# Gated cross-attention and block-quantised MLP: projT laid out by chunks, x loaded by batches, row sums on TensorE, and one residual path

## What was changed

x is loaded with one DMA for each batch, and the order of the loads is another. projT is [P, NC, HT, DC], so that the piece which one accumulating DMA writes is contiguous in a partition; fcabs keeps its shape over the same memory. `sum_rows` on GpSimd is gone: TensorE multiplies projT by minus the identity and adds its 16 tiles up in a PSUM bank (`block_sums`), and VectorE copies that to wsum (`weight_sums`). `result`, `add_result` and y are gone: VectorE makes all eight residuals. `add_bias(0)` is issued last on GpSimd. The orders of TensorE, ScalarE and VectorE are new in many places, and WARM is 64.

```diff
-WARM = 56
+WARM = 64
...
-TURNS = [("xn", 0), ("xn", 1), ("xn", 2), ("xn", 3), ("xn", 4), ("xn", 5), ("fc", 0), ("xn", 6), ("xn", 7),
-         ("fc", 1), ("fc", 2), ("fc", 3), ("fc", 4), ("fc", 5), ("fc", 6), ("fc", 7), ("fc", 8), ("fc", 9),
+TURNS = [("xn", 0), ("xn", 1), ("fc", 0), ("fc", 1), ("xn", 2), ("xn", 3), ("xn", 4), ("xn", 5), ("xn", 6),
+         ("fc", 2), ("xn", 7), ("fc", 3), ("fc", 4), ("fc", 5), ("fc", 6), ("fc", 7), ("fc", 8), ("fc", 9),
          ("fc", 10), ("fc", 11), ("fc", 12), ("fc", 13), ("fc", 14), ("fc", 15)]
...
-        projT = sb("projT", [P, HT, D], BF16)
-        fcabs = projT
+        projT = sb("projT", [P, NC, HT, DC], BF16)
+        fcabs = sb_over("fcabs", [P, HT, D], BF16, "projT")
...
-        psums = sb_over("psums", [P, HT // 2, D], BF16, "x2n")
-        y = sb_over("y", [P, GT, D], F32, "xqT")
...
-        sums_done, total_done, wsum_ready = [sem(f"sums_done{h}") for h in range(2)], sem("total_done"), sem("wsum_ready")
+        sums_ready, wsum_ready = sem("sums_ready"), sem("wsum_ready")
...
+        def per_row(scales):
+
+            return scales.rearrange("p (c d) -> p c d", d=DC).unsqueeze(2).broadcast_to([P, 2, HT, DC])
+
...
-            def load_x(m):
-                sp.dma_start(x[:, m, :], x_dram[m // MB, :, m % MB, :]).then_inc(x_in[m], 16)
+            def load_x(b):
+                sp.dma_start(x[:, MB * b:MB * (b + 1), :], x_dram[b]).then_inc(x_in[b], 16)
...
             def store(m):
-                if m < GT:
-                    sp.wait_ge(y_added[m], 16)
-                else:
-                    sp.wait_ge(y_vector, m - GT + 1)
+                sp.wait_ge(y_vector, m + 1)
                 sp.dma_start(out_dram[m // MB, :, m % MB, :], x[:, m, :]).then_inc(y_out[m], 16)
 
+            load_x(0)
+            load_fc(0)
             load_cols(0)
-            load_x(0)
-            load_x(5)
+            load_x(1)
             load_rows(0)
-            load_x(1)
+            load_x(2)
             load_x(3)
-            load_x(2)
-            load_fc(0)
-            load_x(4)
+            load_fc(1)
+            load_fc_bias()
+            load_cols(1)
             load_rows(1)
-            load_x(6)
-            load_fc(1)
+            load_fc(2)
+            load_cols(2)
             load_fc(3)
-            load_x(7)
-            load_fc(2)
-            load_cols(1)
-            load_cols(2)
             load_cols(3)
+            load_fc(4)
+            load_proj(0)
             load_rows(2)
-            load_fc_bias()
-            load_fc(4)
+            load_proj(1)
+            load_proj(2)
+            load_rows(3)
             load_proj(3)
-            load_proj(0)
-            load_rows(3)
-            load_proj(1)
+            turn_x(0)
+            turn_x(1)
             load_proj_bias()
-            load_proj(2)
-            turn_x(1)
-            turn_x(0)
             turn_x(2)
             turn_x(3)
-            store(0)
             store(1)
             store(2)
             store(3)
             store(4)
+            store(0)
             store(5)
             store(6)
             store(7)
...
             def add_proj(c):
 
                 pool.wait_ge(pfill_done, c // 2 + 1)
-                pool.dma_start(projT[:, :, DC * c:DC * (c + 1)], proj_raw[c], accum_op=ALU.add).then_inc(psum_in[c // 2], 16)
-
-            def sum_rows(half, n):
-
-                cut, at = HT >> (n + 1), slice(2 * DC * half, 2 * DC * (half + 1))
...
-                    nc.gpsimd.tensor_tensor(psums[:, :, at], projT[:, :cut, at], projT[:, cut:, at],
-                                            ALU.add).then_inc(sums_done[half], 1)
-                    return
-                pool.wait_ge(sums_done[half], n)
-                if n < PROJ_CUTS - 1:
-                    nc.gpsimd.tensor_tensor(psums[:, :cut, at], psums[:, :cut, at], psums[:, cut:2 * cut, at],
-                                            ALU.add).then_inc(sums_done[half], 1)
-                    return
-                nc.gpsimd.tensor_tensor(wsum[:, at], psums[:, 0, at], psums[:, 1, at], ALU.add).then_inc(total_done, 1)
-                pool.wait_ge(total_done, half + 1)
-                nc.gpsimd.tensor_scalar(wsum[:, at], wsum[:, at], -1.0, 0.0, ALU.mult, ALU.add).then_inc(wsum_ready, 1)
+                pool.dma_start(projT[:, c], proj_raw[c], accum_op=ALU.add).then_inc(psum_in[c // 2], 16)
...
-            def add_result(m):
-
-                pool.wait_ge(y_scalar, m + 1)
-                if m == 0:
-                    pool.wait_ge(bias_in, 32)
-                pool.dma_start(x[:, m, :], y[:, m, :], accum_op=ALU.add).then_inc(y_added[m], 16)
...
-            add_proj(0)
             add_proj(1)
             gate_bias()
-            add_bias(0)
+            add_proj(0)
             add_bias(1)
+            add_proj(2)
             add_proj(3)
-            add_proj(2)
-            sum_rows(0, 0)
-            sum_rows(0, 1)
-            sum_rows(0, 2)
-            sum_rows(0, 3)
             add_hidden(1)
             add_hidden(2)
-            sum_rows(1, 0)
             add_hidden(3)
-            sum_rows(1, 1)
-            sum_rows(1, 2)
-            sum_rows(1, 3)
-            add_result(0)
-            add_result(1)
-            add_result(2)
-            add_result(3)
+            add_bias(0)
...
+            def block_sums():
+
+                pe.wait_ge(proj_ready, 2)
+                pe.wait_ge(x2_ready, MT)
+                for t in range(HT):
+                    mm = pe.matmul(ps_o[:, GT - 1, :], minus16[:], projT[:, :, t, :], start=(t == 0), stop=(t == HT - 1))
+                mm.then_inc(sums_ready, 1)
+
             def take_off_shift(g, m):
 
-                pe.wait_ge(wsum_ready, 2)
+                pe.wait_ge(wsum_ready, 1)
                 if g == 1:
...
+                if g == 0 and n == 0 and m == GT - 1:
+                    pe.wait_ge(wsum_ready, 1)
...
-                    mm = pe.matmul(result_bank(GT * g + m), hq[g][:, t, m * P:(m + 1) * P], projT[:, t, :],
+                    mm = pe.matmul(result_bank(GT * g + m), hq[g][:, t, m * P:(m + 1) * P], projT[:, :, t, :],
...
             turn("xn", 0)
+            spread_gates()
             turn("xn", 1)
-            spread_gates()
             scores(0, 0)
             scores(0, 1)
+            turn("fc", 0)
+            turn("fc", 1)
             turn("xn", 2)
+            mix(0)
             turn("xn", 3)
-            mix(0)
+            mix(1)
             turn("xn", 4)
-            mix(1)
             scores(1, 0)
+            scores(1, 1)
             turn("xn", 5)
-            scores(1, 1)
-            turn("fc", 0)
+            turn("xn", 6)
             mix(2)
+            turn("fc", 2)
+            turn("xn", 7)
             mix(3)
             scores(2, 0)
...
-            turn("fc", 4)
-            mix(5)
             turn("fc", 5)
             turn("fc", 6)
-            mix(6)
             turn("fc", 7)
-            mix(7)
+            mix(4)
             turn("fc", 8)
             turn("fc", 9)
-            fc(0, 0)
+            mix(5)
             turn("fc", 10)
-            fc(0, 1)
             turn("fc", 11)
             turn("fc", 12)
             turn("fc", 13)
+            mix(6)
+            mix(7)
             turn("fc", 14)
             turn("fc", 15)
+            fc(0, 0)
+            fc(0, 1)
             fc(0, 2)
             fc(0, 3)
             fc(0, 4)
@@ -577,60 +544,61 @@
...
             fc(1, 15)
+            block_sums()
+            project(0, 0, 2)
+            project(0, 1, 2)
             project(0, 0, 0)
-            project(0, 0, 2)
-            project(0, 0, 3)
             project(0, 0, 1)
             project(0, 1, 0)
-            project(0, 1, 1)
-            project(0, 1, 2)
+            project(0, 0, 3)
             project(0, 1, 3)
             project(0, 2, 2)
             project(0, 2, 3)
+            project(0, 2, 0)
+            project(0, 1, 1)
+            take_off_shift(0, 0)
+            project(0, 2, 1)
...
-            project(0, 3, 1)
-            project(0, 3, 2)
-            take_off_shift(1, 0)
-            take_off_shift(1, 3)
-            take_off_shift(1, 2)
-            project(1, 0, 0)
             project(1, 0, 2)
-            project(1, 1, 0)
-            project(1, 1, 2)
-            take_off_shift(1, 1)
             project(1, 0, 1)
             project(1, 0, 3)
-            project(0, 3, 3)
-            project(1, 1, 3)
+            project(0, 3, 0)
+            project(1, 1, 0)
             project(1, 1, 1)
+            project(1, 2, 1)
+            project(1, 1, 2)
...
-            project(1, 6, 1)
-            project(1, 5, 2)
+            project(1, 3, 3)
+            project(1, 6, 2)
+            project(0, 3, 3)
             project(1, 6, 0)
+            project(1, 4, 3)
             project(1, 7, 0)
-            project(1, 3, 3)
             project(1, 7, 1)
-            project(1, 6, 2)
-            project(1, 4, 3)
+            project(1, 5, 3)
```

(249 more changed lines are left out.)

3 lines of the change are left out of this document (removed).

## The computation

```python
# x (32, 256, 512), ctx (32, 256, 512)
h = einsum('eth,efh->etf', layernorm(x), ctx); g = gelu_tanh(h)
x = x + tanh(g_xattn) * einsum('etf,efh->eth', g, ctx)
# block_quant: blocks of 32 along K share the exponent of their largest magnitude, 3 mantissa bits
h = gelu(block_quant(layernorm(x)) @ block_quant(w_fc).T + b_fc)        # 512 -> 2048
x = x + tanh(g_ffn) * (block_quant(h) @ block_quant(w_proj).T + b_proj)  # 2048 -> 512
```

## Where the time went without the edit

| | before |
|---|---|
| median of 3 runs | 157.43 us (156.63 to 157.94) |
| the profiled execution | 156.69 us, span of its slowest core 154.9 us |
| spans of the 8 cores | 152.2 to 154.9 us |
| TensorE matmuls / weight loads, busy | 118.3 us (76%) / 72.1 us (47%) |
| VectorE, busy | 105.9 us (68%) |
| ScalarE, busy | 81.1 us (52%) |
| GpSimd, busy | 52.2 us (34%) |
| DMA | 25.03 MB in 19597 packets, 13316 of them under 512 B |
| DMAs of GpSimd's queue (software_dynamic) | 10320 packets, 6.82 MB, 42.4% of 16 engines' span |
| DMAs of the other engines' queues (hardware_dynamic) | 9264 packets, 18.10 MB, 40.8% |

### Its profile

One profiled execution on the slowest core, in us unless ns is written; L12 is line 12 of the kernel. 1 busy time (PEld: TensorE's weight loads), 2 busy tenths in 40 slices (PEclk: granted clock), 3 DMA queues, 4 the chain that ended last, 5 costly groups with the idle time before them and its releaser, 6 DMA issues.

```text
span 154.9 us, 1833 instructions; the slowest of 8 cores (152.2 to 154.9 us)
## 1 busy us (share of the span) xinstructions
PE 118.3 (76%) x655; PEld 72.1 (47%) x658; DVE 105.9 (68%) x169; ACT 81.1 (52%) x108; POOL 52.2 (34%) x61
## 2 busy tenths in 40 slices
PE   5805998079999999999899300009999997999990
PEld 5803983068588677778344000003444442444440
DVE  1117930791398969999999289911949997999441
ACT  3401337150978899989899700405689287330000
POOL 1012600330030004059920579930045995242000
PEclk9975599957999999999999985555999999999999
DMA  4999999999997515001999999999969672099333
GB/s 134 126 316 312 268 308 363 344 296 332 353 280 236 197 40 102 0 6 10 80 81 97 144 179 185 159 85 97 89 64 142 86 102 38 0 157 252 133 135 138
DMA packets 19597, 25.03 MB, mean 162 GB/s; under 512 B 13316, under 2 KB 13316, under 8 KB 18692
## 3 DMA queue, kind: packets, MB, share of 16 engines
q0 software_dynamic: 10320, 6.82, 42.4%
q1 hardware_dynamic: 9264, 18.10, 40.8%
q10 hardware_dynamic: 4, 0.00, 0.0%
HBM read 14.95 MB, written 2.10 MB: 110 GB/s over the span
## 4 chain that ended last, share of the span: by engine, by line
PE 30%; DMA 30%; DVE 19%; POOL 9%; SPq 6%; issue 3%; POOLq 0%; DVEq 0%
DMA projT<-proj_tail 16%; DMA ctx<-cols_dram 13%; PE ps_h L442 8%; PE ps_h L499 5%; PE ps_o L458 5%; PE ps_t L499 4%; POOL psums L325 4%; SPq L210 3%; DVE pabs L928 3%; PE ps_o L499 3%; POOL psums L330 2%; DVE xmax L870 2%; SPq L220 2%; DVE projT L949 2%; DVE xq L888 2%
## 5 line engine op out<-in xcount | busy, mean ns | idle before, releaser
L475 PE MATMUL ps_h<-xqT,fcT 128*128 128x512 bf16 x64 | 17.0, 410 | 17.8 <-issue 17.8
L685 ACT ACTIVATE habs<-hid 128x1024 bf16<-128x1024 bf16 x16 | 16.7, 1063 | 13.3 <-DVE hmax L970 9.8
L442 PE MATMUL ps_h<-norm,ctx 128*128 128x256 f32 (+1 forms) x80 | 19.1, 406 | 5.4 <-DMA ctx<-cols_dram 5.4
L442 PEld LDWEIGHTS ps_h<-norm,ctx 128*128 128x128 f32 x80 | 16.0, 244 | 8.2 <-issue 6.6
L475 PEld LDWEIGHTS ps_h<-xqT,fcT 128*128 128x128 bf16 x64 | 6.4, 103 | 26.1 <-issue 20.0
L828 DVE BATCH_NORM_STATS2 bn<-x 128x6 f32<-128x512 f32 x8 | 5.3, 688 | 16.2 <-DMA x<-x_dram 16.2
L475 PE MATMUL ps_t<-xqT,fcT 128*128 128x512 bf16 x64 | 15.7, 389 | 0.8 <-ACT fcT L649 0.8
L458 PE MATMUL ps_o<-ctx,act 128*128 128x512 f32 x32 | 15.2, 604 | 0.0
L675 ACT ACTIVATE hid<-ps_h,fc_bias 128x512 f32<-128x512 f32 x16 | 10.6, 692 | 8.6 <-PE ps_h L475 8.6
L422 PE MATMUL ps_t<-eye,fc_raw 128*128 128x128 f32 x64 | 15.0, 278 | 0.1
L499 PE MATMUL ps_o<-projT,hq 128*128 128x512 bf16 x62 | 14.2, 379 | 0.1
(11 more groups left out here) (90 smaller groups left out, 237.8 us busy)
## 6 DMA issues: line engine op xcount, KB each, us to landing
fc_raw<-w_fc_dram SPq DMA_DIRECT2D x3, 1024.0 KB, 20.0
ctx<-cols_dram SPq DMA_DIRECT2D x4, 512.0 KB, 21.4
x<-x_dram SPq DMA_DIRECT2D x8, 256.0 KB, 9.3
ctx<-rows_dram SPq DMA_DIRECT2D x4, 512.0 KB, 17.2
proj_tail<-w_proj_dram SPq DMA_DIRECT2D x2, 1024.0 KB, 25.0
proj_front<-w_proj_dram SPq DMA_DIRECT2D x2, 1024.0 KB, 23.6
x<-proj_bias POOLq DMA_DIRECT2D x2, 1024.0 KB, 23.8
out_dram<-x SPq DMA_DIRECT2D x8, 256.0 KB, 2.1
```

Source lines behind the costliest of these rows:

```text
L442: mm = pe.matmul(ps_h[:, b % RING, c * S + tokens.start:c * S + tokens.stop], cols[:, b, k, c * P:(c + 1) * P], xnT[:, b % RING, k, tokens ...
L475: mm = pe.matmul(hidden_bank(t), fcT[:, t, k, :], xqT[:, GT * g:GT * (g + 1), k, :], start=(k == 0), stop=(k == KT - 1))
L685: nc.scalar.activation(habs[:, c % RING, 2 * k:2 * k + 2, :], upper(hid[g][:, t:t + 2, :]), ACT.Abs).then_inc(habs_ready, 1)
```

## Measured

The edit cost 11.1% of the run time.

| | before | changed |
|---|---|---|
| median | 157.03 us of 4 runs (156.22 to 157.94) | 174.66 us of 4 runs (173.53 to 175.25) |
| ratio, 95% interval | | 1.111 (1.100 to 1.122) |
| spans by core, profiled execution | 152.2 to 154.9 us | cores 0, 1, 4, 5: 163.6 to 171.7 us; cores 2, 3, 6, 7: 130.6 to 134.6 us |
| mean granted clock of these cores | 0.875 to 0.900 | 0.772 to 0.789; 0.949 to 0.960 |
| the same two kernels, measured again later | 155.4 to 156.5 us in the 4 of 11 runs without a core at 0.81; median span of the cores at full clock 152.9 us | 136.01 us of 6 runs (135.17 to 137.41), ratio 0.870 (0.865 to 0.875) |

The forecast was 146.5 us (140 to 153), faster; on record is 174.66 us, slower.

The account below looks back on a forecast made before the run. The kernel was taken as bound by its DMA queues, not an engine. Transposes -12.5, front -1, sums +3.5 give -10 us, perhaps 1 us more without row-sum stalls, about -11: 146.5 us, range 140 to 153 us.

Parts of the forecast that it names:

- The front: Up to the first MLP layer: earlier cols of batch 1 gain only 1 us, since turns and mixes keep TensorE busy.
- the fourth batch's tokens ready at 82 us: Ahead of the second group's first layer: the token tile is ready at about 82 us, against 86 us before.
- projT's adds land in 6 to 10 us: Accumulating DMAs into projT: with contiguous chunks the four land in 6 to 10 us, against 25.2 us (front ones 14.8).
- The transposes land with them: Before the second group's first layer: transposes land 8 to 10 us after the tokens, so it starts 12 to 13 us earlier.
- The sums on TensorE: From the second group's first layer to the end, TensorE nearly full: 16 added sum matmuls cost 3.5 us.
- The strongest way to end slower: VectorE waits for sums, second group's rounding starts 4 us late, transposes stay slow: 161 us; chance of slower 0.04.

## Afterwards

### Why the prediction was wrong

**The measured outcome, its main cause.** The changed kernel took 174.66 us because, in all four recorded executions, one or two of the chip's pairs of cores (0 and 1, 4 and 5, 6 and 7) ran at a low granted TensorE clock and their last transposing DMAs landed late. In the traced execution that clock was 0.8125, between the two usual levels of 1.2 and 2.4 GHz, from 14 or 15 us on whenever TensorE was busy. Over the four executions it was 14 cores with spans of 163.6 to 173.5 us, against 130.6 to 134.6 us for the 18 others. The slowest core at the low grant and a full-clock core of the same execution differ by 41 us: 10 us up to the end of the first group's first layer (80.3 against 70.1 us), 21 us in TensorE's idle stretch ahead of the second group's (29.4 against 8.3 us), 10 us from there to the end (62.1 against 52.2 us). Counted along what the last layer waits for, the rounding of the fourth batch ends 6.5 us later (74.4 against 68.0 us), its transposing DMA lets the second group's layer begin 35.2 instead of 10.4 us after that, and the rest takes 10 us more. So some 16 us are the lower clock, and 25 us are the last transposing DMAs that landed late. The last projT adds landed late with them: 31.2 us where a full-clock core had 9.8 us, with the DMA engines counted as busy at 33 GB/s.

**The change does not by itself bring the low grant.** The changed kernel, untouched, measured again later (the repeat) took 136.0 us (ratio 0.870) with no core at the low grant in six executions, while the kernel before had pairs at it on that chip in 7 of 11, on another chip in 6 of 7, and on a third in none of 7. Beside the recorded executions of the changed kernel it had none in four (156.2 to 157.9 us), so both orders occur. Its cost for the kernel before was some 11 us (medians of 163.8 against 152.9 us). What picks a pair, and on which day and chip, stays open: a dense start, which the recorded traces suggested (the full-clock pairs each had one core that paused 1.8 or 2.5 us ahead of its first scores and fell to the lower level), was contradicted by the repeat. The variants with a longer pause there or without the warming matmuls had no low grant either, but the changed kernel was not measured on their chip, so they show nothing on it.

The Trainium skill, "TensorE: Matmul & The Clock Gate", in Part 1 on the clock gate, "Seeing it yourself", tells of a peak-current limiter that holds a die of four cores at 13/16 of the clock once three of its cores run dense matmuls. The level, 0.8125, agrees with this trace. The extent does not: the grant took pairs (cores 4 and 5 with 6 and 7 at 1.0), and all eight cores ran dense matmuls at a grant of 1.0 for 47 us and more in the repeat; here the measurement decides.

**The late landing stays open in its cause.** It was traced on the four low-grant cores of one recorded execution; the other ten have spans of the same length (164.6 to 173.5 us), and no other run shows it. Moving the bias add and projT's last adds behind the transposes gave two low-grant pairs at 142 us, 12 us above the rest, thus without it; but the low-grant pairs of the kernel with the old load order (9 us above the rest) and those of the kernel before with projT's new layout (10 to 12 us) lacked it too, with the accumulating DMAs in place. Only one pair of the last was traced (idle stretches of 11.6 and 11.9 us), the others are judged by their spans. So neither the low grant nor the neighbourhood of those DMAs is enough for it.

**Taken at full clock, the direction was right and the size was not.** The slowest core of the repeat against that of the kernel before: the first group's layer ends at 72.4 instead of 86.6 us (14.2 us less), the idle stretch is 10.2 instead of 17.9 us (7.7 us less), and from the second group's layer to the end it takes 53.0 instead of 50.3 us (2.7 us more). That is 19.2 us, and the spans are 135.6 and 154.9 us; the forecast had 11 us.

- *The front, all up to the first MLP layer, gives 1 us, since TensorE is kept busy by turns and mixes.* This step failed by 13 us. The forecast also had the fourth batch's tokens ready at 82 us, 4 us sooner than before, with no reason given; they were at 70.3 us. The kernel before was not kept busy: from 10 to 30 us TensorE worked 13.6 of 20 us, at a granted clock of 0.74 on average, because each pause took it to the lower level. With the loads alone put back in their old order the full-clock cores took 139.8 instead of 132.9 us, and on the slowest core the layer ended at 77.4 instead of 72.4 us, so 5 to 7 of the 14 us are the order of the loads; the rest came with the new orders of the engines and was not taken apart.
- *projT's adds land in 6 to 10 us.* Right in the repeat, with 7.6 and 9.6 us; with the layout alone it was 8.2 and 15.4 us.
- *The transposes land with them, and that is worth 12.5 us.* Wrong. With the layout alone TensorE's idle stretch was 16.7 us, against 17.9 us, and the full-clock cores gained 2.7 us. The transposes' 256-byte packets go about one to one with the other queue's packets, so what counts is how many packets stand beside them and how long each takes: 643 of them against 636 packets of a bias add in 8 us. The Trainium skill states turns by packet between the queues of a DMA engine in "DMA: Bandwidth & Descriptors", "Queues, rings and completion order"; the counts of this trace agree with that. What set the landing was the bias add: with it moved behind the transposes the idle stretch fell from 10.2 to 2.3 us and the time to 131.2 us; with only projT's last adds moved, which are issued when the transposes are nearly through, it was 8.7 us and 134.2 us. The change as made had already taken one of the two bias adds away from there.
- *The sums on TensorE cost 3.5 us.* Right: 3.45 us for 16 matmuls.
- *The strongest way to end slower: VectorE stops in order for the sums, and the second group's rounding comes late.* It did not happen: TensorE shows no wait of note after the second layer's start in the repeat, whose remainder is longer by 2.7 us, less than the sums themselves. The way in which it did end slower, a lower clock and late transposing DMAs on some cores, was not in the forecast at all; nothing in the rows of the kernel before showed it.

### What to carry to other kernels

When a time is that of the slowest of eight cores, read spans and granted clock core by core before any line: 131 and 172 us from one program in one execution are two different questions, and repeat both kernels on another chip before the change is blamed. When a short-packet DMA waits beside accumulating ones, count the other queue's packets and their length in that stretch, and move the ones that nobody waits for behind it: here one bias add was worth 6 us, and larger pieces for the needed adds 1 us of the wait. An early pause of TensorE costs more than its length, for the matmuls behind it run at the lower clock: with the old order of the loads the same 32 matmuls took 5.55 us behind a pause of 5.4 us, and 3.8 us without it.

### What the runs showed of the hardware

- A granted TensorE clock of 0.8125 on pairs of neighbouring cores, set at 14 to 15 us in the recorded profile and at 43 us in the kernel with projT's new layout alone, and back at the same level after an idle stretch; it made spans longer by 9 to 12 us in the kernels where nothing else was seen to go with it.
- In the recorded runs of the changed kernel the traced cores at it (0, 1, 4 and 5) also had a stretch of some 20 us in which few 4096-byte packets started: on core 4, from 90 to 100 us, 53 of them with a median of 0.48 us as elsewhere but a mean of 1.7 us and a longest of 6.7 us (7.0 us on core 5), with all compute engines idle.
